# Scaling and normalising on VectorE instead of GpSimd behind the last attention, and one transpose step earlier

## The chip, the core and the metric

The kernel runs on one core of a Trainium2 chip. A core has TensorE (matrix products into PSUM), VectorE, ScalarE and GpSimd (elementwise work), SyncE (which issues most DMAs here) and 16 DMA engines. Each engine works through its own queue of instructions in order and waits on semaphores for the others. TensorE's clock is granted at one of two levels, 2.4 GHz (shown as 1.00 in the profile) or 1.2 GHz (0.50).

The metric is the device time of one execution in microseconds (us), as the median over runs. The kernel before takes 3367.97 us (three runs, 3364.2 to 3370.55).

## What is computed

One pre-norm cross-attention layer with an MLP, on 16 batches of 512 queries by 256 channels, with 1601 context rows each, 16 heads of 16 channels, all in float32. Cut to what matters:

```
qn = layer_norm(Q) * ln_q_g + ln_q_b
q, k, v = qn @ Wq + bq, KV @ Wk + bk, KV @ Wv + bv      (split into 16 heads)
ctx = softmax(q k^T / sqrt(16)) v
x = Q + (ctx @ Wo + bo)
h = layer_norm(x) * ln_ff_g + ln_ff_b
return x + silu(h @ W1 + b1) @ W2 + b2
```

## The kernel before

Each batch is worked in four quarters of four heads. The loops over batches and quarters are the same on all engines (`walk`): a prologue, four quarters per batch, and an epilogue. Within a quarter the order of every engine is written out by hand in strings (`TENSOR`, `SCALAR`, `VECTOR`). While the attention of batch b runs, the part behind the attention of batch b-1 (output projection, layer norm, MLP) is spread between its pieces. For the last batch nothing is left to spread it into, so it runs alone, in the epilogue. All that the change touches lies there.

The epilogue's steps, for two halves of 256 queries (hf 0 and 1):

- ScalarE copies the last quarter's sums out of PSUM (`copy_group`, o_sb). VectorE inverts the denominators in two stages (`invert_denominators`, ending at L1037 with denom). GpSimd multiplies and adds (`scale_group`, L671 and L672), which completes attT.
- TensorE projects each half with Wo (L1209, "wo"). VectorE adds the result to resid (L931) and takes mean and variance and a first guess of 1/sqrt (`take_moments`, L908 to L923).
- GpSimd refines the guess in three rounds of four operations on 128x2 elements (L630 to L633, a Newton iteration) and writes h with two operations on 128x256 (L635): `normalise_sum`. Then it adds the MLP's last bias to resid (`add_mlp_bias`, L660).
- TensorE transposes h (L1212, "h"), ScalarE scales it into hT (L745), TensorE multiplies by W1 in four steps per half (L1216, "w1"), and ScalarE reads each step with four operations (L751, L752). VectorE finishes the SiLU (L968). TensorE multiplies by W2 (L1220, "w2"), VectorE adds (L931), and SyncE issues the stores.

The list `LATE` is the order of TensorE's steps in the epilogue. ScalarE's order (`LATE_ACT`: its h and w1 steps) and VectorE's (`LATE_DVE`: wo and w2) are cut from it, and the semaphore counts are positions in these lists. The PSUM banks of h and w1 steps turn through a ring of three (`LATE_RING`), so a step may begin when ScalarE has read the step three places ahead of it in LATE_ACT. A step w1 also waits until the hT of its half is written.

Each float32 product is two matmul instructions in the trace: a w1 step of four products shows as x8.

Of the kernel before, what the change touches and what calls it, by code (L numbers as in the profile page):

```python
# [32 lines left out]
ALU = mybir.AluOpType  # L33
# [3 lines left out]
B, LQ, D = 16, 512, 256  # L37
# [88 lines left out]
def kept(q, keep):  # L126
# [16 lines left out]
LATER = BEFORE + sum(map(len, FIRST)) - PER_BATCH  # L143


LATE = ([("wo", 0), ("wo", 1), ("h", 0)] + [("w1", (0, m)) for m in range(4)] + [("h", 1)]
        + [("w1", (1, m)) for m in range(4)] + [("w2", (hf, i)) for hf in range(2) for i in range(2)])
LATE_ACT = [step for step in LATE if step[0] in ("h", "w1")]
LATE_DVE = [step for step in LATE if step[0] in ("wo", "w2")]
LATE_RING = 3  # L150
# [104 lines left out]
def xattn_kernel(nc, x, ctx, wq, bq, wk, bk, wv, bv, wo, bo, w1, b1, w2, b2, gq, cq, gf, cf, out):  # L255
    with ExitStack() as stack:
        def sb(name, shape, dt=F32):
            return stack.enter_context(nc.sbuf_tensor(name, shape, dt))

        def sem(name):  # L260
            return stack.enter_context(nc.semaphore(name))
# [39 lines left out]
        o_sb = sb("o_sb", [P, LQ])  # L301
        denom = sb("denom", [P, LQ])
# [3 lines left out]
        attT = sb("attT", [P, 2, LQ])  # L306
        stats = sb("stats", [P, QT, 6])
        moments = sb("moments", [P, QT, 2])
        rstd, half_var, newton = (sb(n, [P, QT]) for n in ("rstd", "half_var", "newton"))
        resid = [sb(f"resid{i}", [P, 2, D]) for i in range(2)]  # L310
# [20 lines left out]
        hT_of, ffT_of, h_of = [hT, late_hT], [ffT, late_ff], [h_nat, late_h]  # L331
# [40 lines left out]
        h_guessed = sem("h_guessed")  # L372
# [17 lines left out]
        inverted = sem("inverted")  # L390
        att_ready = sem("att_ready")
# [6 lines left out]
        h_ready = sem("h_ready")  # L398
# [18 lines left out]
        def per_quarter(n, b, q, more):  # L417

            return b * (4 * n) + (n * q + more)
# [183 lines left out]
        def _(pool):  # L603
# [16 lines left out]
            def follow(ins):  # L620

                seq.inc(ins)
                wait_apart(pool, pool_seq, seq.value)

            def normalise(src, dst, tiles, ready, first=0):

                y, v, t = (m[:, first:first + tiles] for m in (rstd, half_var, newton))

                for _ in range(3):
                    follow(nc.gpsimd.tensor_tensor(t, y, y, ALU.mult))  # L630
                    follow(nc.gpsimd.tensor_tensor(t, t, v, ALU.mult))
                    follow(nc.gpsimd.tensor_scalar(t, t, 1.5, None, ALU.add))
                    follow(nc.gpsimd.tensor_tensor(y, y, t, ALU.mult))  # L633
                for n in range(tiles):
                    last = nc.gpsimd.tensor_scalar(dst[:, n, :], src[:, n, :], moments[:, first + n, 0:1],  # L635
                                                   rstd[:, first + n:first + n + 1],
                                                   ALU.subtract, ALU.mult)
                last.then_inc(ready, 1)
# [6 lines left out]
            def normalise_sum(b, hf, late=0):  # L645

                pool.wait_ge(h_guessed, b * 2 + (hf + 1))
                normalise(resid[hf], h_of[late], 2, h_ready, 2 * late)

            def add_output_bias(b, hf):  # L650

                pool.wait_ge(resid_landed[hf], b * 16 + 16)
                nc.gpsimd.tensor_tensor(resid[hf][:, :, :], resid[hf][:, :, :],
                                        bo_row[:, :].unsqueeze(1).broadcast_to((P, 2, D)),
                                        ALU.add).then_inc(resid_ready, 1)

            def add_mlp_bias(b, hf):

                pool.wait_ge(h_ready, b * 2 + (hf + 1))
                nc.gpsimd.tensor_tensor(resid[hf][:, :, :], resid[hf][:, :, :],  # L660
                                        b2_row[:, :].unsqueeze(1).broadcast_to((P, 2, D)),
                                        ALU.add).then_inc(mlp_biased, 1)

            def scale_group(b, q):


                pool.wait_ge(inverted, per_quarter(1, b, q, 1))
                if q % 2 == 0:
                    nc.gpsimd.tensor_tensor(attT[:, q // 2, :], o_sb[:, :], denom[:, :], ALU.mult).then_inc(att_ready, 1)  # L669
                else:  # L670
                    follow(nc.gpsimd.tensor_tensor(o_sb[:, :], o_sb[:, :], denom[:, :], ALU.mult))  # L671
                    nc.gpsimd.tensor_tensor(attT[:, q // 2, :], attT[:, q // 2, :], o_sb[:, :], ALU.add)\  # L672
                        .then_inc(att_ready, 1)
# [49 lines left out]
            def epilogue(start):  # L723
                for hf in range(2):
                    add_output_bias(B - 1, hf)
                scale_group(B - 1, 3)
                for hf in range(2):
                    normalise_sum(B - 1, hf, hf)
                    add_mlp_bias(B - 1, hf)

            walk(pool, prologue, quarter, epilogue, [(seq, POOL_SEQ_PER_BATCH)])
# [2 lines left out]
        def _(act):  # L734
# [20 lines left out]
            def late_step(n, kind, arg):  # L755

                act.wait_ge(late_ready, LATE.index((kind, arg)) + 1)
                hf = arg if kind == "h" else arg[0]
# [135 lines left out]
        def _(dve):  # L894
            seq = Tally(dve_seq)

            def link(ins):

                seq.inc(ins)
                dve.wait_ge(dve_seq, seq.value)  # L900

            def take_moments(src, tiles, stage, guessed, free, first=0):


                y, v = (m[:, first:first + tiles] for m in (rstd, half_var))
                if stage == 0:
                    for n in range(tiles):
                        seq.inc(nc.vector.bn_stats(stats[:, first + n, :], src[:, n, :]))  # L908
                elif stage == 1:

                    for semaphore, value in free:
                        wait_apart(dve, semaphore, value)

                    wait_apart(dve, dve_seq, seq.value)
                    for n in range(tiles):
                        seq.inc(nc.vector.bn_aggr(moments[:, first + n, :], stats[:, first + n, :]))
                else:
                    dve.wait_ge(dve_seq, seq.value)
                    link(nc.vector.tensor_scalar(v, moments[:, first:first + tiles, 1], EPS, None, ALU.add))

                    link(nc.vector.tensor_scalar(y.bitcast(I32), v.bitcast(I32), -0.5, float(0x5F3759DF),
                                                 ALU.mult, ALU.add))
                    nc.vector.tensor_scalar(v, v, -0.5, None, ALU.mult).then_inc(guessed, 1)  # L923
# [21 lines left out]
            def late_sum(kind, arg):  # L945

                hf = arg if kind == "wo" else arg[0]
                dve.wait_ge(late_ready, LATE.index((kind, arg)) + 1)
                if kind == "wo":
# [7 lines left out]
            def late_moments(hf):  # L957

                dve.wait_ge(late_added, LATE_DVE.index(("wo", hf)) + 1)
                for stage in range(STAGES):  # L960
                    take_moments(resid[hf], 2, stage, h_guessed, [] if hf else [(h_ready, (B - 1) * 2)], 2 * hf)
# [61 lines left out]
            def invert_denominators(b, q, stage):  # L1023

                blocks = denom[:, :].rearrange("p (c r) -> p c r", r=32)
                if stage == 0:

                    dve.wait_ge(o_copied, per_quarter(1, b, q, 1))  # L1030
                    seq.inc(nc.vector.transpose(denom[:, :], o_sb[:, :]))
                else:

                    dve.wait_ge(dve_seq, seq.value)
                    link(nc.vector.reciprocal(inverse[:, :, 1], blocks[:, :, DH - q % 2]))
                    first = 1 - q % 2
                    nc.vector.transpose(denom[:, :].rearrange("p (c e r) -> p c e r", e=2, r=DH),  # L1037
                                        inverse[:, :, first:first + 2].unsqueeze(3).broadcast_to((P, LQ // 32, 2, DH)))\
                        .then_inc(inverted, 1)
# [54 lines left out]
            def quarter(b, q, start, steps):  # L1094
# [4 lines left out]
                for what in VECTOR[q]:  # L1099
# [28 lines left out]
                    else:  # L1128
                        step = next(sums if what == "a" else adds)
                        if step:  # L1130
                            add_step(b - 1, start, *step)

            def epilogue(start):
                for stage in range(2):
                    invert_denominators(B - 1, 3, stage)
                for hf in range(2):
                    late_sum("wo", hf)
                    late_moments(hf)
                for kind, arg in LATE_ACT:
                    if kind == "w1":  # L1140
                        late_silu(*arg)
                for kind, arg in LATE_DVE[2:]:
                    late_sum(kind, arg)
# [4 lines left out]
        def _(pe):  # L1148
# [203 lines left out]
            def epilogue(start):  # L1352
# [4 lines left out]
                pe.wait_ge(side_read, step_value(start, -1))  # L1357
                for kind, arg in LATE:
                    todo = products(kind, arg)
# [26 lines left out]
```

## Time and profile before

| what | value |
|---|---|
| median of three runs | 3367.97 us |
| profiled execution, device time | 3365.9 us |
| its span, first to last instruction | 3364.1 us |
| mean granted TensorE clock over the span | 0.988 |
| end of the last attention's sums (ScalarE's copy begins) | 3308.68 us |
| epilogue, from there to the end of the span | 55.4 us |

The profiled execution was some 2 us shorter than the median of the runs. Times in rows are us from the span's start. A row of the chain or the timeline gives start, duration, engine, and what it is; `x8` counts merged instructions, and brackets give the engine's idle time before it and what ended it.

### The profile page before, as it was taken

The page shows a single profiled execution, that of the slowest core. Times are in us where ns is not written, and L with a number is a line of the kernel's source. Part 1 is how long each engine was busy: PE and PEld are TensorE (multiplying, and loading weights), DVE is VectorE, ACT ScalarE, POOL GpSimd, SP SyncE. Part 2 cuts the span into 40 slices and gives each one's busy share as a digit, 9 for nine tenths or more (in the row PEclk, how much of TensorE's full clock was granted, in tenths as well). Part 3 has the DMA queues.
Part 4 walks back from the last instruction along what each step waited for, and adds up shares of the span by engine and source line. Part 5 has one row for each costly group of instructions (what it writes and reads, how often), then busy time and mean ns, then how long its engine had stood idle before and what let it go on. Part 6 is the DMA issues. An engine that isn't in the chain of part 4 may idle for free.

```text
span 3364.1 us, 51841 instructions
## 1 busy us (share of the span) xinstructions
PE 3274.1 (97%) x19204; PEld 1599.7 (48%) x19204; DVE 2598.1 (77%) x4741; ACT 2165.5 (64%) x2731; POOL 974.0 (29%) x1341
## 2 busy tenths in 40 slices
PE   5899999999999999999999999999999999999987
PEld 2344444554445455444554445455444554445435
DVE  5787878777887877778777887877878787887761
ACT  1466667666666666667666666666666666666754
POOL 4132324213342232324213332232324223332202
PEclk7899999999999999999999999999999999999998
DMA  5322222322223331232322222331222322222200
GB/s 105 58 46 49 39 52 52 59 53 37 49 46 54 60 58 36 40 52 52 58 53 37 48 46 53 60 58 37 41 52 49 59 52 37 50 45 40 46 7 13
DMA packets 201789, 162.93 MB, mean 48 GB/s; under 512 B 142912, under 2 KB 182848, under 8 KB 198464
## 3 DMA queue, kind: packets, MB, share of 16 engines
q1 hardware_dynamic: 200384, 158.89, 26.3%
q8 instruction: 152, 2.49, 0.3%
q10 hardware_dynamic: 1152, 0.72, 0.1%
q14 instruction: 101, 0.83, 0.1%
HBM read 46.43 MB, written 8.39 MB: 16 GB/s over the span
## 4 chain that ended last, share of the span: by engine, by line
PE 80%; SPq 13%; DVE 3%; DMA 2%; issue 1%; ACT 1%; POOL 0%; ACTq 0%; DVEq 0%
PE o_ps L1286 19%; PE rows_ps L1252 18%; PE scores L1267 18%; SPq L443 8%; PE side L1220 6%; PE side L1197 5%; PE side L1216 5%; PE side L1205 4%; SPq L491 3%; DVE chunk_max L1051 2%; PE side L1201 2%; DMA x_nat<-in_x 1%; SPq L514 1%; PE side L1209 1%; DMA q_stack<-q_parts 1%
## 5 line engine op out<-in xcount | busy, mean ns | idle before, releaser
L1051 DVE TENSOR_REDUCE chunk_max<-rows_ps 128x1 f32<-128x512 f32 (+1 forms) x3328 | 2108.4, 666 | 596.3 <-PE rows_ps L1252 580.2
L839 ACT ACTIVATE probs<-scores 128x1024 f32<-128x1024 f32 (+1 forms) x1664 | 1633.1, 1020 | 732.8 <-PE scores L1267 615.4
L1252 PE MATMUL rows_ps<-k_stack,q_stack 96*128 96x512 bf16 (+1 forms) x4096 | 1140.4, 337 | 32.2 <-DVE chunk_max L1051 23.2
L1267 PE MATMUL scores<-q_stack,k_stack 99*128 99x512 bf16 (+1 forms) x3328 | 991.2, 380 | 7.2 <-ACT probs L839 5.6
L1286 PE MATMUL o_ps<-probs,v_sb 128*32 128x512 f32 x6656 | 809.3, 600 | 0.2 <-ACT o_sb L828 0.2
L1252 PEld LDWEIGHTS rows_ps<-k_stack,q_stack 96*128 96x128 bf16 x4096 | 342.7, 97 | 673.1 <-DVE chunk_max L1051 437.3
L1267 PEld LDWEIGHTS scores<-q_stack,k_stack 99*128 99x128 bf16 (+1 forms) x3328 | 321.4, 99 | 372.9 <-issue 63.0
L1286 PEld LDWEIGHTS o_ps<-probs,v_sb 128*32 128x32 f32 x6656 | 170.8, 109 | 408.2 <-issue 347.0
L671 POOL TENSOR_TENSOR o_sb<-o_sb,denom 128x512 f32<-128x512 f32 x32 | 40.7, 1271 | 1089.8 <-DVE denom L1037 1089.8
L1220 PE MATMUL side<-w_sb,ffT 128*128 128x256 f32 x960 | 266.7, 381 | 0.2 <-DVE ffT L984 0.2
L1216 PE MATMUL side<-hT,w_sb 128*128 128x256 f32 x968 | 266.4, 380 | 0.0
L1205 PEld LDWEIGHTS side<-wv_sb,ctxT 128*128 128x128 f32 x1612 | 230.4, 188 | 49.9 <-issue 12.9
L1205 PE MATMUL side<-wv_sb,ctxT 128*128 128x128 f32 x1612 | 236.6, 275 | 0.0
L1197 PE MATMUL side<-ctxT,wk_sb 128*128 128x512 f32 x496 | 207.0, 513 | 0.0
L1216 PEld LDWEIGHTS side<-hT,w_sb 128*128 128x128 f32 x968 | 183.0, 190 | 50.0 <-issue 0.2
L1220 PEld LDWEIGHTS side<-w_sb,ffT 128*128 128x128 f32 x960 | 180.0, 190 | 53.0 <-issue 1.1
L630 POOL TENSOR_TENSOR newton<-rstd 128x2 f32<-128x2 f32 (+1 forms) x144 | 40.8, 283 | 500.3 <-DVE half_var L923 492.7
L669 POOL TENSOR_TENSOR attT<-o_sb,denom 128x512 f32<-128x512 f32 x32 | 42.0, 1311 | 419.2 <-DVE denom L1037 419.2
L615 POOL TENSOR_TENSOR rest<-whole,k_parts 128x512 f32<-128x512 f32 x124 | 117.2, 945 | 158.7 <-ACT k_parts L804 149.8
L810 ACT ACTIVATE ffT<-side,half_b 128x256 f32<-128x256 f32 x240 | 100.7, 472 | 76.1 <-PE side L1216 74.3
L616 POOL TENSOR_TENSOR k_parts<-whole,k_parts 128x512 bf16<-128x512 f32 x124 | 124.0, 1000 | 0.0
L984 DVE SCALAR_TENSOR_TENSOR ffT<-tanh_sb,ffT 128x512 f32<-128x512 f32 x120 | 105.3, 877 | 22.3 <-ACT tanh_sb L818 22.3
(125 smaller groups left out, 2051.4 us busy)
## 6 DMA issues: line engine op xcount, KB each, us to landing
k_stack<-k_parts SPq DMA_DIRECT2D x768, 50.0 KB, 2.2
k_stack<-k_stack SPq DMA_DIRECT2D x192, 200.1 KB, 5.6
ctx_blocks<-in_ctx SPq DMA_DIRECT2D x188, 128.0 KB, 3.1
q_stack<-q_stack SPq DMA_DIRECT2D x192, 64.0 KB, 3.4
q_stack<-q_parts SPq DMA_DIRECT2D x756, 16.0 KB, 1.8
x_nat<-in_x SPq DMA_DIRECT2D x16, 512.0 KB, 4.0
resid<-in_x SPq DMA_DIRECT2D x32, 256.0 KB, 3.4
out<-resid SPq DMA_DIRECT2D x32, 256.0 KB, 2.3
```

The source lines that it names most:

```text
L443: queue.dma_start(dst[16 * slot:16 * slot + 16, h, :], src[16 * h:16 * h + 16, part, :])\
L615: seq.inc(nc.gpsimd.tensor_tensor(rest[:, 0:w], src, first, ALU.subtract))
L616: seq.inc(nc.gpsimd.tensor_tensor(second, src, first, ALU.subtract))
L839: nc.scalar.activation(probs[0:rows, probs_of(b, q, t), 2 * LQ * pair:2 * LQ * (pair + 1)], scores[0:rows, 2 * LQ * pair:2 * LQ * (pair + ...
L1051: nc.vector.tensor_reduce(dst, src, AX.X, ALU.max).then_inc(rows_read, 1)
L1197: ins = nc.tensor.matmul(side[:, 0:width(arg)], wk_sb[:, j, P * s:P * (s + 1)], ctxT[:, j, CHUNK * arg:CHUNK * arg + width(arg)], start=(j ...
L1205: ins = nc.tensor.matmul(side[0:rows, P * t:P * (t + 1)], ctxT[:, j, P * i:P * i + rows], wv_sb[:, j, P * s:P * (s + 1)], start=(j == 0), ...
L1216: ins = nc.tensor.matmul(side[:, QH * i:QH * (i + 1)], w1_sb[:, j, P * m:P * (m + 1)], hT_of[hf][:, j, :], start=(j == 0), stop=(j == KC - 1))
L1220: ins = nc.tensor.matmul(side[:, 0:D], ffT_of[hf][:, j, P * t:P * (t + 1)], w2_sb[:, j, :], start=(j == 0), stop=(j == FM - 1))
L1252: last = nc.tensor.matmul(rows_ps[:, m % 2, d0:d0 + w], q_stack[s][0:STACK, h, P * t:P * (t + 1)], k_stack[s][0:STACK, h, k0:k0 + w], star ...
L1267: ins = nc.tensor.matmul(scores[0:keys_in(t), LQ * j:LQ * (j + 1)], k_stack[s][:, h, P * t:P * t + keys_in(t)], q_stack[s][:, h, :], start ...
L1286: last = nc.tensor.matmul(o_ps[32 * j:32 * j + 32, :], v_sb[q // 2][0:rows, t, col:col + 32], probs[0:rows, probs_of(b, q, t), LQ * j:LQ * ...
```

## The change

GpSimd's `scale_group` and `normalise_sum` are taken out of the epilogue, and VectorE gets the same operations as `late_scale` and `late_normalise`. Each operation that depends on the one before goes through `link`, which waits for VectorE's own semaphore. `late_normalise(0)` stands ahead of the second half's sum and moments in VectorE's queue. GpSimd keeps the two bias additions, now behind VectorE's h. In LATE, the step h of the second half moves in front of the first half's last w1 step; the banks of these two steps swap with it.

```diff
-LATE = ([("wo", 0), ("wo", 1), ("h", 0)] + [("w1", (0, m)) for m in range(4)] + [("h", 1)]
+LATE = ([("wo", 0), ("wo", 1), ("h", 0)] + [("w1", (0, m)) for m in range(3)] + [("h", 1), ("w1", (0, 3))]
...
-                scale_group(B - 1, 3)
                 for hf in range(2):
-                    normalise_sum(B - 1, hf, hf)
                     add_mlp_bias(B - 1, hf)
...
+            def late_scale():
+
+                dve.wait_ge(inverted, per_quarter(1, B - 1, 3, 1))
+                link(nc.vector.tensor_tensor(o_sb[:, :], o_sb[:, :], denom[:, :], ALU.mult))
+                nc.vector.tensor_tensor(attT[:, 1, :], attT[:, 1, :], o_sb[:, :], ALU.add).then_inc(att_ready, 1)
+
+            def late_normalise(hf):
+
+                y, v, t = (m[:, 2 * hf:2 * hf + 2] for m in (rstd, half_var, newton))
+                dve.wait_ge(h_guessed, (B - 1) * 2 + (hf + 1))
+                for _ in range(3):
+                    link(nc.vector.tensor_tensor(t, y, y, ALU.mult))
+                    link(nc.vector.tensor_tensor(t, t, v, ALU.mult))
+                    link(nc.vector.tensor_scalar(t, t, 1.5, None, ALU.add))
+                    link(nc.vector.tensor_tensor(y, y, t, ALU.mult))
+                for n in range(2):
+                    last = nc.vector.tensor_scalar(h_of[hf][:, n, :], resid[hf][:, n, :], moments[:, 2 * hf + n, 0:1],
+                                                   rstd[:, 2 * hf + n:2 * hf + n + 1], ALU.subtract, ALU.mult)
+                last.then_inc(h_ready, 1)
+
             def epilogue(start):
                 for stage in range(2):
                     invert_denominators(B - 1, 3, stage)
+                late_scale()
                 for hf in range(2):
                     late_sum("wo", hf)
                     late_moments(hf)
+                    late_normalise(hf)
```

VectorE's queue in the epilogue, from the inverted denominators to the second half's moments, before:

```order
L1037 STREAM_TRANSPOSE denom<-inverse 128x512
L931 TENSOR_TENSOR resid<-scores,resid 128x512
L908 BN_STATS stats<-resid 128x6 x2
L916 BN_AGGR moments<-stats 128x2 x2
L919 TENSOR_SCALAR half_var<-moments 128x2
L921 TENSOR_SCALAR rstd<-half_var 128x2
L923 TENSOR_SCALAR half_var<-half_var 128x2
L931 TENSOR_TENSOR resid<-scores,resid 128x512
```

The same queue now, up to the first round of the iteration (lines 1134 and 1135 are `late_scale`, 1142 to 1145 one round of `late_normalise`):

```order
L1035 STREAM_TRANSPOSE denom<-inverse 128x512
L1134 TENSOR_TENSOR o_sb<-o_sb,denom 128x512
L1135 TENSOR_TENSOR attT<-attT,o_sb 128x512
L929 TENSOR_TENSOR resid<-scores,resid 128x512
L906 BN_STATS stats<-resid 128x6 x2
L914 BN_AGGR moments<-stats 128x2 x2
L917 TENSOR_SCALAR half_var<-moments 128x2
L919 TENSOR_SCALAR rstd<-half_var 128x2
L921 TENSOR_SCALAR half_var<-half_var 128x2
L1142 TENSOR_TENSOR newton<-rstd 128x2
L1143 TENSOR_TENSOR newton<-newton,half_var 128x2
L1144 TENSOR_SCALAR newton<-newton 128x2
```

The two scaling operations stand between the inversion and the first sum, and the first half's iteration stands where the second half's sum stood.

Still VectorE, now, the end of that iteration's third round and what follows it (L1147 writes h):

```order
L1144 TENSOR_SCALAR newton<-newton 128x2
L1145 TENSOR_TENSOR rstd<-rstd,newton 128x2
L1147 TENSOR_SCALAR h_nat<-resid,moments,rstd 128x256 x2
L929 TENSOR_TENSOR resid<-scores,resid 128x512
L906 BN_STATS stats<-resid 128x6 x2
```

The second half's sum and moments come behind twelve small operations and the two that write h; its own iteration follows them in the same way.

TensorE's queue in the epilogue, from the first half's h to W2, before (hT and h_nat are the first half's, probs holds the second half's h and hT):

```order
L1212 MATMUL scores<-ident,h_nat 128x128 x4
L1216 MATMUL scores<-hT,w_sb 128x256 x4
L1216 MATMUL side<-hT,w_sb 128x256 x4
L1216 MATMUL scores<-hT,w_sb 128x256 x8
L1212 MATMUL side<-ident,probs 128x128 x4
L1216 MATMUL scores<-probs,w_sb 128x256 x8
L1216 MATMUL side<-probs,w_sb 128x256 x4
```

And now:

```order
L1232 MATMUL scores<-ident,h_nat 128x128 x4
L1236 MATMUL scores<-hT,w_sb 128x256 x4
L1236 MATMUL side<-hT,w_sb 128x256 x4
L1236 MATMUL scores<-hT,w_sb 128x256 x4
L1232 MATMUL scores<-ident,probs 128x128 x4
L1236 MATMUL side<-hT,w_sb 128x256 x4
L1236 MATMUL scores<-probs,w_sb 128x256 x8
```

The second half's transposes stand one w1 step earlier, and one step of the first half now stands between them and the second half's first w1 step. ScalarE's reads of these steps move in the same way.

## Rows read from the trace of the kernel before

**Rows 1.** The page's head and its row of TensorE's busy time.

```profile
span 3364.1 us, 51841 instructions
...
PE 3274.1 (97%) x19204; PEld 1599.7 (48%) x19204; DVE 2598.1 (77%) x4741; ACT 2165.5 (64%) x2731; POOL 974.0 (29%) x1341
```

**Rows 2.** Chain that ended last, first pause: start us, us, what.

```profile
3310.33 0.72 DVE denom L1037
...
3311.12 1.27 POOL o_sb L671
...
3312.46 1.27 POOL attT L672
...
3313.86 3.76 PE scores L1209 x8
```

**Rows 3.** The same chain, second pause and the first w1 steps.

```profile
3319.92 0.18 DVE half_var L923
...
3323.61 2.45 POOL h_nat L635 x2
...
3326.10 1.13 PE scores L1212 x4
...
3328.33 3.78 PE scores L1216 x8
3332.11 1.80 PE side L1216 x8
```

**Rows 4.** Timeline of all engines, 3306 to 3340 us: start, us, engine, operation, idle.

```profile
3306.31 1.27 POOL L653 TENSOR_TENSOR resid<-resid,bo_row 128x512 f32<-128x512 f32 x1 [9.49 <-DMA resid<-in_x]
...
3333.31 1.27 POOL L660 TENSOR_TENSOR resid<-resid,b_row 128x512 f32<-128x512 f32 x1
...
3333.75 1.37 DVE L968 SCALAR_TENSOR_TENSOR ffT<-tanh_sb,ffT 128x512 f32<-128x512 f32 x1 [11.36 <-ACT tanh_sb L752]
...
3335.55 0.69 DVE L968 SCALAR_TENSOR_TENSOR ffT<-probs,ffT 128x512 f32<-128x512 f32 x1 [0.43 <-ACT probs L752]
3335.68 0.47 ACT L751 ACTIVATE ffT<-scores,half_b 128x256 f32<-128x256 f32 x1 [0.16 <-PE scores L1216]
...
3337.40 0.47 ACT L751 ACTIVATE ffT<-scores,half_b 128x256 f32<-128x256 f32 x1 [0.16 <-PE scores L1216]
...
3340.03 3.69 PE L1216 MATMUL scores<-probs,w_sb 128*128 128x256 f32 x16 [2.23 <-ACT probs L745]
```

**Rows 5.** Timeline of VectorE, sums and moments of the epilogue.

```profile
3317.65 0.69 DVE L931 TENSOR_TENSOR resid<-scores,resid 128x512 f32<-128x512 f32 x1 [6.61 <-PE scores L1209]
3318.38 0.75 DVE L908 BATCH_NORM_STATS2 stats<-resid 128x6 f32<-128x256 f32 x2
...
3319.52 0.17 DVE L919 TENSOR_SCALAR half_var<-moments 128x2 f32<-128x2 f32 x1
3319.72 0.17 DVE L921 TENSOR_SCALAR rstd<-half_var 128x2 int32<-128x2 int32 x1
...
3357.57 0.42 DVE L931 TENSOR_TENSOR resid<-o_ps,resid 128x256 f32<-128x256 f32 x1 [3.03 <-PE o_ps L1220]
```

**Rows 6.** Source line 1063, small tensor operations of VectorE: ns min/median/max.

```profile
L1063 DVE TENSOR_TENSOR neg_max<-neg_max,neg_parts x128: 174/174/1158, 97.8 to 3260.2; 128x16 f32<-128x16 f32 x128
```

**Rows 7.** Timeline of the prologue: a GpSimd memset and VectorE beside it.

```profile
24.66 21.59 POOL L695 MEMSET k_stack<- 3x12808 bf16 x2
...
39.00 7.40 DVE L1085 TENSOR_SCALAR probs<-denom,bv_col 128x128 f32<-128x128 f32 x2
```

**Rows 8.** Stretches: us, busy PE PEld DVE ACT POOL, granted clock, DMA.

```profile
3308.68:3313.86 5.18, 0.00 (x0) 0.03 (x1) 1.68 (x3) 0.58 (x1) 2.52 (x2) 0.79 0.00 0
3313.86:3317.63 3.77, 3.77 (x9) 3.05 (x10) 0.00 (x0) 0.00 (x0) 0.00 (x0) 0.50 0.02 4
...
3319.85:3326.10 6.25, 0.00 (x0) 0.00 (x1) 2.33 (x10) 0.00 (x0) 4.85 (x14) 0.66 0.00 0
...
3337.80:3340.03 2.23, 0.00 (x2) 0.03 (x1) 0.86 (x2) 2.08 (x6) 0.00 (x0) 1.00 0.00 0
```

## The prediction

> **What bounds the kernel now.** I read the head of the page first: TensorE is busy for 97% of the span [rows 1], so over the loop nothing but less TensorE work would help, and the change removes none. It touches only the epilogue, the last 55 us. There I followed the chain that ended last through its pauses, the places where TensorE stands still. Three belong to this change. In the first, the chain leaves VectorE's inversion at 3311.05 (3310.33 plus 0.72), goes through two GpSimd operations, and TensorE starts at 3313.86 [rows 2]. In the second it leaves VectorE's guess at 3320.10, goes through GpSimd's iteration and its two operations that write h, and TensorE starts at 3326.10 [rows 3]. In the third TensorE idles 2.23 us before the second half's first w1 step, released by ScalarE's hT [rows 4]. Then I asked for the granted clock in the pauses and after [rows 8]: in the first two it falls, and the work behind them runs at half speed. Everything outside these places is taken as unchanged. VectorE's and GpSimd's loops hold the same instructions; only their epilogues differ.
>
> **Part 1, the scaling.** Removed from the path: 3313.86 - 3311.05 = 2.81 us. Added: two VectorE operations on 128x512 with both inputs in SBUF. The nearest row is the SiLU operation, 0.69 us undisturbed [rows 4], and VectorE's gap between linked operations is 0.03 (0.17 long, 0.20 apart [rows 5]). So 2 x 0.69 + 2 x 0.03 + 0.05 for the release of TensorE = 1.49, a gain of **1.3 us**. All of it lies on the path: TensorE, ScalarE and GpSimd have nothing else to do there. VectorE's queue holds nothing in between that is due earlier.
>
> **Part 2, the normalising.** Removed: 3326.10 - 3320.10 = 6.00 us, of which 3.51 is the iteration up to 3323.61 and 2.45 writing h [rows 3]. Added: twelve linked operations on 128x2. VectorE's operations of that shape stand 0.20 apart [rows 5], and its small two-input operations also take 0.174 at the median [rows 6], so 12 x 0.20 = 2.4. Then two operations that write 128x256 from SBUF with a scalar per row. No undisturbed row shows that form. Its bounds are two small operations (2 x 0.17 = 0.34) and two additions of this size (2 x 0.42 = 0.84); I take the nearest row, the two statistics operations, which read the same resid from SBUF in 0.75 [rows 5]. With 0.05 for the release that is 3.2, a gain of **2.8 us** (2.7 to 3.2).
>
> The Trainium skill (VectorE: DVE Perf Modes, Mode 2×_2P) says that an operation with one tensor source in SBUF can take two float32 elements per cycle. By that, an estimate from the slope between 0.42 and 0.69 gives 0.28 for each, and the sum would gain 0.2 us more. No undisturbed row here shows which holds.
>
> The same edit puts VectorE's second sum, moments and iteration behind the first h. The second half's h is due when TensorE ends the third w1 step, where ScalarE starts reading it at 3335.68 [rows 4]: 9.6 us behind the first half's release. VectorE needs 2.45 for sum to guess (3317.65 to 3320.10 [rows 3, 5]) and 3.2 for the rest, 5.7 together. So 3.9 us cover it. If TensorE ran at full clock throughout, the due time would come 2.5 us earlier (half of 1.13, and 3.78 against 1.80 [rows 3]) and 1.4 would be left. GpSimd's bias additions (1.27 each) now follow VectorE's h. They are due before W2's sums, more than 10 us later, and cost nothing.
>
> **Part 3, the earlier transposes.** ScalarE is what TensorE waits for in the third pause. It starts its reads of the third and fourth w1 steps at 3335.68 and 3337.40, 1.72 apart [rows 4], and comes to the second half's h only behind both. Moved in front of the fourth step, the h read begins one such read earlier, and so does hT: a gain of **1.7 us** of the 2.23. The fourth step's products (about 1.8 us) fill TensorE while ScalarE works on h; about half a microsecond of pause stays. The delayed ScalarE read of the fourth step delays nothing: its bank is wanted again two steps later, and its SiLU only by W2, four steps later. SyncE's queue is not touched; both stores stay behind the last sums.
>
> **Part 4, the clock.** Work behind the first two pauses ran at the lower level: the first Wo half took 3.76, at 0.50 [rows 2, 8], the transposes 1.13 and the first w1 step 3.78, where the next w1 step of the same size took 1.80 [rows 3]. Against full level that is 1.96 + 0.56 + 1.98 = 4.5 us on the path. The pauses shrink from 5.18 to 3.9 and from 6.25 to 3.45. The pause of 2.23 left the level up (1.00), and in the two long ones the mean of 0.79 and 0.66 means that it held for 3.0 and 2.0 us before it fell [rows 8]. The new pauses outlast both, so I expect it to fall again and most of the cost to stay. Bounds: 4.5 regained if it holds in both, 1.8 lost if one more w1 step runs at the lower level. I take a fifth of the cost back, **0.9 us**.
>
> **The sum.** 1.3 + 2.8 + 1.7 + 0.9 = 6.7 us. Against the profiled execution's own 3365.9 us this gives 3359.2; that execution was 2.1 us under the median of the runs, and against the median, 3367.97, it gives **3361.3 us**. That is 0.199% less, and 0.2% (6.7 us) is about what a measurement of this kernel can tell from no change; so the forecast stands on the bound itself.
>
> **The rivals.**
>
> *The level holds in the shorter pauses.* For it: 2.23 us did no harm [rows 8], and the second new pause is nearer to that than to 6.25. Against: the level fell 2.0 us into one pause. One of the two pauses saved gains 2.0 to 2.5 beyond the first three parts, both 4.5: 3357.6 to 3360.
>
> *The third pause stays.* If ScalarE's read of h still ends as late as before (h written late by VectorE, or the fourth step's read in front again), part 3 is worth nothing: 6.7 - 1.7 = 5.0, 3363.0 us. Against it speak the 3.9 us of cover and the order, in which h now stands ahead on TensorE and ScalarE alike.
>
> *GpSimd blocks VectorE.* VectorE's SiLU operation that began 0.44 us behind a GpSimd addition took 1.37 instead of 0.69, and in the prologue two operations of the very form that now writes h stood until GpSimd's memset ended at 46.25 [rows 4, 7]. In the new order that could strike the scaling, if GpSimd's bias addition for the second half ran beside it: up to 1.3 us back, a gain of 5.4 and 3362.6 us. Against: that addition waits for a load and was over at 3307.58 [rows 4], 3.5 us before the scaling begins. The other bias additions stand beside the second half's sum and moments, under the cover worked out above. The Trainium skill (SBUF — State Buffer, Who interferes with whom) names this a lock on a port pair that the two engines share, under which the later instruction waits for the whole of the earlier one; rows 4 agree, as the SiLU ran from the GpSimd addition's end, 3334.58, in about its normal time.
>
> *The clock stays down; slower.* If the chopped work behind the new pauses does not raise the level until W2, all w1 steps run at the lower one: seven more than before at 1.96 each, 13.7 us, against 5.8 gained by the first three parts: 3375.8 us. It outweighs the gain from the third further step on. Against: in the old run the level was back by the second w1 step [rows 3], and in the new order the w1 steps follow each other with less pause, not more.
>
> **How the numbers follow.** Forecast 0.67, level holds 0.18, third pause stays 0.06, GpSimd blocks 0.06, clock stays down 0.03. Faster by over 0.2%: half of the forecast (0.33) and nearly all of the first rival (0.16), 0.49. Slower by over 0.2%: the last rival, 0.03. Within 0.2%: the rest, 0.48. The range runs from both pauses saved (3357.6) to the first three parts less one more slow w1 step (3367.97 - 5.8 + 1.8 = 3364.0), the latter widened by 1.5 for the scatter of the runs, which lie 3.8 under and 2.6 over their median: 3357.5 to 3365.5.
>
> **What would show it.** The chain should go from the inversion to TensorE in about 1.5 us and from the guess to the transposes in about 3.2, with no GpSimd in it; the pause before the second half's first w1 step should be near 0.5 us with ScalarE's hT as its releaser; the granted clock behind the first two pauses should read 0.50 again. Wrong would be: VectorE's two operations that write h longer than 0.84, the pause still at 2.2, a w1 step of 3.8 us in the second half, or a difference in the loop before 3308 us.

## The result, and the profile after

The changed kernel takes 3359.39 us (median of 10 runs, 3352.19 to 3364.7) against 3367.58 for the kernel before (10 runs, 3362.89 to 3371.35) on the same chip; the ratio is 0.9975, with a 95% interval of 0.9967 to 0.9983. That is faster by 8 us where 6.7 were forecast, and 1.9 us under the forecast time of 3361.3. Two later comparisons, told below, gave ratios of 0.9988 and 0.9992, so the first one stands on the lucky side of the same gain.

The profiled execution took 3362.1 us. The head of its page answers to [rows 1]:

```profile
span 3360.2 us, 51841 instructions
...
PE 3275.9 (97%) x19204; PEld 1600.8 (48%) x19204; DVE 2605.1 (78%) x4771; ACT 2165.6 (64%) x2731; POOL 960.8 (29%) x1311
```

Thirty VectorE instructions more and thirty GpSimd instructions fewer; TensorE has as much to do as before. The chain that ended last, in the epilogue of the changed kernel (start us, us, what), answers to [rows 2, 3]:

```profile
3309.93 0.59 ACT o_sb L826
...
3311.58 0.72 DVE denom L1035
...
3312.32 0.70 DVE o_sb L1134
...
3313.05 0.70 DVE attT L1135
...
3313.89 3.77 PE scores L1229 x8
...
3319.95 0.18 DVE half_var L921
...
3322.86 0.42 DVE h_nat L1147
...
3323.32 1.13 PE scores L1232 x4
...
3325.54 3.78 PE scores L1236 x8
3329.32 2.12 PE side L1236 x8
...
3335.83 3.69 PE scores L1236 x16
...
3356.83 0.42 DVE resid L929
```

GpSimd is gone from the chain. From the inversion's end (3312.30) to TensorE it takes 1.59 us instead of 2.81, from the guess (3320.13) to the transposes 3.19 instead of 6.00. Inside the latter stretch, the first of the twelve small operations and the two that write h, from the timeline:

```profile
3320.15 0.16 DVE L1142 TENSOR_TENSOR newton<-rstd 128x2 f32<-128x2 f32 x1
...
3322.53 0.73 DVE L1147 TENSOR_SCALAR h_nat<-resid,moments,rstd 128x256 f32<-128x256 f32 x2
```

Of the kernel before, two rows that were not shown frame its epilogue, ScalarE's last copy and VectorE's last addition:

```profile
3308.68 0.59 ACT o_sb L828
...
3361.03 0.42 DVE resid L931
```

So the epilogue from that copy to that addition took 52.35 us before and takes 46.90 now: 5.45 us less. The copy itself began 1.25 us later in the second trace, though the loop ahead of it has the same instructions. This measure, from copy to addition, leaves the loop out, and the experiments are read by it.

Four stretches of the changed kernel (us, busy PE PEld DVE ACT POOL, granted clock): the second pause, the first w1 step, the second, and the third pause. They answer to [rows 8].

```profile
3320.47:3323.32 2.85, 0.00 (x1) 0.01 (x1) 2.47 (x14) 0.00 (x0) 0.00 (x0) 0.97 0.00 0
3325.54:3329.32 3.78, 3.78 (x9) 3.06 (x10) 2.70 (x15) 0.00 (x0) 0.55 (x1) 0.50 0.01 2
3329.32:3331.44 2.12, 2.12 (x10) 1.78 (x9) 0.48 (x1) 1.57 (x4) 0.71 (x1) 0.84 0.00 0
3335.33:3335.83 0.50, 0.00 (x1) 0.03 (x1) 0.17 (x1) 0.50 (x2) 0.00 (x0) 1.00 0.00 0
```

The third pause is 0.50 us instead of 2.23. The second is even shorter than forecast, 2.85 instead of 3.45, but only because it begins later: the second Wo half ended 2.81 us after the first (2.22 before), with the clock low for longer, and nothing on the path waited for it. The clock fell in this pause all the same: the transposes still took 1.13 and the first w1 step 3.78, and part of the second w1 step ran low too (2.12 instead of 1.80). The cost of the clock did not shrink at all.

### The profile page after: what moved, and what is told of

Same layout as the page of the kernel before. It is cut to its first block, busy times and chain, and to the rows that moved or that the text cites. A ratio compares the mean times of both kernels' runs of the same rounds, so it can differ in the third digit from the quotient of the medians.

```text
span 3360.2 us, 51841 instructions
## 1 busy us (share of the span) xinstructions
PE 3275.9 (97%) x19204; PEld 1600.8 (48%) x19204; DVE 2605.1 (78%) x4771; ACT 2165.6 (64%) x2731; POOL 960.8 (29%) x1311
## 4 chain that ended last, share of the span: by engine, by line
PE 83%; SPq 10%; DVE 3%; DMA 1%; issue 1%; ACT 1%; ACTq 0%; DVEq 0%
PE o_ps L1306 20%; PE rows_ps L1272 19%; PE scores L1287 18%; PE side L1240 6%; SPq L443 6%; PE side L1236 5%; PE side L1217 5%; PE side L1225 4%; SPq L491 3%; DVE chunk_max L1049 2%; PE side L1221 2%; PE side L1229 1%; DMA x_nat<-in_x 1%; SPq L514 1%; PE side L1211 0%
```

## The experiments

**Theory A**: each of the three parts shortens its own pause, by 5.8 us together, all on the path; the clock behind the first two pauses costs what it did; and what the whole time does beyond that is the loop's scatter. In the first expectations put on record (the second run of the changed kernel, below) theory A had that remainder as the clock, and theory B as the loop; with the last batch of runs theory A took over the loop. The rivals: the remainder, or most of the gain, is the clock (the latter is theory C below), a part comes back in another pause, or GpSimd blocks VectorE.

**Each part alone.** The scaling alone is the kernel before with this edit, GpSimd's normalising and the order of the steps left in place:

```diff
-                scale_group(B - 1, 3)
...
                     invert_denominators(B - 1, 3, stage)
+                late_scale()
```

> The kernel before with only the scaling on VectorE; GpSimd normalises, the steps stand in the old order. Read from the profile, since one time cannot tell 1.3 us. Theory A (each part shortens its own pause and no other): first pause 4.0 us instead of 5.2, second 6.25 and third 2.23 as before; from ScalarE's last copy to the end 1.2 us less than before, 54.2, if the clock takes the same course. Rival (the gain comes back in a later pause): 55.4 as before.

The three kernels with one part alone, and the two kernels after them, are read from one trace each. Four of the five ran once (3362.07 to 3367.04 us), and a single time cannot tell 1 to 3 us. The chain in the epilogue of this one:

```profile
3310.59 0.59 ACT o_sb L827
...
3314.56 3.77 PE scores L1229 x8
...
3332.80 2.25 PE side L1236 x8
...
3362.16 0.43 DVE resid L930
```

From copy to addition 51.57 us, 0.78 less than before. The first pause gave its 1.2 us (3.97 from copy to TensorE instead of 5.18); 0.45 went to the second w1 step, which ran partly low (2.25 against 1.80). From the copy to the end of the span it is 54.6 where theory A said 54.2. The difference is that clock; no other pause grew (5.99 from the guess to the transposes, 6.00 before).

The normalising alone:

```diff
-                    normalise_sum(B - 1, hf, hf)
                     add_mlp_bias(B - 1, hf)
...
                     late_moments(hf)
+                    late_normalise(hf)
```

> The kernel before with only the normalising on VectorE; GpSimd scales, the steps stand in the old order. Theory A: first pause 5.2, second 3.5 instead of 6.25, third 2.23: from the last copy to the end 2.8 us less than before, 52.6, with the clock as before. Rival (VectorE, now with both halves' iterations in its queue, is late with the second half's h): the third pause grows above 2.23.

The chain, then from its timeline the second half's first w1 step with TensorE's idle time before it:

```profile
3312.09 0.59 ACT o_sb L827
...
3323.34 0.18 DVE half_var L922
...
3326.71 0.67 PE scores L1232 x4
...
3328.48 3.64 PE scores L1236 x8
...
3360.96 0.42 DVE resid L930
```

```profile
3339.96 3.69 PE L1236 MATMUL scores<-probs,w_sb 128*128 128x256 f32 x16 [2.22 <-ACT probs L744]
```

From the guess's end (3323.52) to the transposes 3.19, as in the full change, and the third pause is 2.22: the rival of a late second half falls. The epilogue is 48.87 us, 3.48 less than before. That is the 2.81 of the pause and 0.67 of clock: in this execution the level stood through the whole second pause (3.44 us at a granted clock of 1.00) and through the transposes (0.67 instead of 1.13), and fell just before the w1 step, which took 3.64. So a shorter pause can give a little of the clock back; in the changed kernel it did not.

The order alone:

```diff
-LATE = ([("wo", 0), ("wo", 1), ("h", 0)] + [("w1", (0, m)) for m in range(4)] + [("h", 1)]
+LATE = ([("wo", 0), ("wo", 1), ("h", 0)] + [("w1", (0, m)) for m in range(3)] + [("h", 1), ("w1", (0, 3))]
```

> The kernel before with nothing but the second half's h in front of the first half's last w1 step; GpSimd still scales and normalises. Theory A: the third pause goes from 2.23 to 0.5, the others stay at 5.2 and 6.25; 1.7 us less than before, 3365.9 us. Rival (h of the second half, written by GpSimd, comes too late for the earlier place): the pause moves in front of the transposes, no gain, 3367.6 us.

The chain's two ends, and the third pause from the timeline:

```profile
3313.57 0.59 ACT o_sb L828
...
3364.01 0.42 DVE resid L931
```

```profile
3343.01 2.18 PE L1216 MATMUL scores<-probs,w_sb 128*128 128x256 f32 x9 [0.50 <-ACT probs L745]
```

The pause is 0.50 and the epilogue 50.44 us, 1.91 less than before (1.73 of pause, the rest a first w1 step of 3.65 and a second one of 1.73). The whole time shows nothing of it: 3365.63 us, ratio 1.0, interval 0.9988 to 1.0011. A gain of 1.7 us is less than half of what this interval spans on either side.

The three pauses, each shortened alone, add up to 1.21 + 2.81 + 1.73 = 5.75 us. The epilogues add up to 6.17, the clock having come out differently each time.

**The cover of the second half.** The iteration of the second half alone was doubled:

```diff
-                for _ in range(3):
+                for _ in range(3 + 3 * hf):
```

> The changed kernel with six rounds of the iteration instead of three for the second half only (2.4 us more on VectorE). If the second half's h has over 2.4 us of cover, as worked out from the rows (3.9): third pause 0.5 us as in the changed kernel, transposes not delayed, the same time from the copy to the last addition. If the cover is smaller: TensorE pauses before the second half's transposes by what is missing.

VectorE's second h and the products around it, from the timeline:

```profile
3331.15 0.73 DVE L1147 TENSOR_SCALAR probs<-resid,moments,rstd 128x256 f32<-128x256 f32 x2
...
3333.75 0.60 PE L1232 MATMUL scores<-ident,probs 128*128 128x128 f32 x4
...
3336.58 3.69 PE L1236 MATMUL scores<-probs,w_sb 128*128 128x256 f32 x16 [0.50 <-ACT probs L743]
```

The second h is done at 3331.88, still 1.9 us ahead of its transposes, and the pause stays 0.50. From copy to addition it took 46.81 us against 46.90. With the 2.4 us that were added, the cover is 4.3 us where 3.9 were worked out.

**GpSimd beside the scaling.** GpSimd's second bias addition was held back until the inversion is done:

```diff
                 for hf in range(2):
+                    if hf:
+                        pool.wait_ge(inverted, per_quarter(1, B - 1, 3, 1))
                     add_output_bias(B - 1, hf)
```

> The changed kernel, with GpSimd's bias addition for the second half held back until VectorE's inversion is done, so that it runs beside the scaling. If GpSimd blocks VectorE: the second scaling operation takes 0.69 plus up to 1.27 us and the first pause is 5.1 to 5.3 us instead of 4.0. If the two run side by side: 0.69 each and 4.0.

From the timeline (start us, us, engine, operation, idle before):

```profile
3312.36 0.69 DVE L1136 TENSOR_TENSOR o_sb<-o_sb,denom 128x512 f32<-128x512 f32 x1
3312.41 1.77 POOL L653 TENSOR_TENSOR resid<-resid,bo_row 128x512 f32<-128x512 f32 x1 [14.32 <-DVE denom L1037]
3313.09 1.63 DVE L1137 TENSOR_TENSOR attT<-attT,o_sb 128x512 f32<-128x512 f32 x1
```

Each stretched the other: the first scaling operation, which began before GpSimd's addition, kept its 0.69; the addition took 1.77 instead of 1.27, and the second scaling operation 1.63 instead of 0.69. TensorE's pause grew from 4.03 to 4.98 us. The epilogue grew by 0.32 only, to 47.22, as the w1 steps behind the second pause took 3.54 and 1.73 in this execution instead of 3.78 and 2.12. So the third rival's mechanism is real, at 0.95 us; in the changed kernel it does not occur, since the addition is over before the scaling begins. The Trainium skill (SBUF — State Buffer, Who interferes with whom) says that the engine which starts first keeps the shared ports for its whole instruction. The trace agrees: the addition ends at 3314.18, half a microsecond later than alone, and the second scaling operation ends 0.54 us behind it.

**The clock.** Throwaway products keep TensorE busy in its pauses. They write a PSUM bank that W2 overwrites later. In the changed kernel:

```diff
+                def fill(n):
+                    for _ in range(n):
+                        nc.tensor.matmul(rows_ps[:, 1, :], ident_bf[:, :], k_parts[:, 0, 0:CHUNK], start=True, stop=True)
+
+                fill(16)
                 for kind, arg in LATE:
+                    if (kind, arg) == ("h", 0):
+                        fill(11)
                     todo = products(kind, arg)
```

> The changed kernel with 16 throwaway products of 512 columns in TensorE's first pause and 11 in the second (into a PSUM bank that W2 overwrites). Theory A: the clock holds at 1.00, the first Wo half takes 1.8 us instead of 3.77, the transposes 0.5 instead of 1.13, the first w1 step 1.8 instead of 3.78: some 4.5 to 5 us less than the changed kernel, 3354.5 us, with less scatter. Theory B (the slow work behind the pauses is not the clock): the stretches stay at 3.8 us, no change, 3359.4 us.

The kernel before got the same lines with 21 and 25:

> The kernel before with 21 and 25 such products in its longer pauses. Theory A: 4.5 us less than before, 3363 us; the difference to the changed kernel with throwaway products is then the three pauses alone, 5.8 us. Theory C (most of the change's gain is the clock): the two kernels with throwaway products lie within 4 us of each other.

The chain of the changed kernel with fillings, then that of the kernel before with them:

```profile
3308.81 0.59 ACT o_sb L826
...
3320.36 0.67 PE scores L1232 x4
...
3322.13 3.55 PE scores L1236 x8
...
3352.79 0.42 DVE resid L929
```

```profile
3309.97 0.59 ACT o_sb L828
...
3358.18 0.42 DVE resid L931
```

The epilogue of the kernel before falls by 4.14 us, from 52.35 to 48.21, with no pause changed by more than 0.07: that is what the clock cost it. Its whole time shows nothing of it (3365.49 us, ratio 1.0, where 3363 was expected). In the changed kernel the fillings gave 2.92 us of the epilogue, where 4.5 to 5 were expected of the whole time, which came to 3360.57 us instead of 3354.5. The first w1 step still ran low: the eleven products end 1.58 us ahead of the transposes, and the level fell in the 1.10 us behind these, in which ScalarE scales them (mean clock 0.90). In the kernel before with fillings the same two gaps, 1.38 and 1.10 us, left the level up; what tells the two apart is open. So a third filling was added there:

```diff
                         fill(11)
+                    if (kind, arg) == ("w1", (0, 0)):
+                        fill(4)
```

> The changed kernel with throwaway products in the first two pauses (16 and 11) and 4 more behind the first half's transposes, while ScalarE scales them. Theory A: the clock then holds through, and the first w1 step takes 1.8 to 2.0 us instead of the 3.55 that it still took with fillings in the two pauses alone; from the last copy to the end 45.8 us instead of 47.4; 3359 us. Rival (the products filled in delay the real ones): the w1 step at 1.8 but the transposes or the step begin over 0.3 us later.

Stretches of that kernel: the first pause, the first Wo half, and the first w1 step.

```profile
3313.96:3317.86 3.90, 3.40 (x16) 1.36 (x16) 3.06 (x5) 0.59 (x1) 0.00 (x0) 1.00 0.00 0
3317.86:3319.87 2.01, 2.01 (x9) 1.80 (x10) 0.00 (x0) 0.00 (x0) 0.00 (x0) 1.00 0.00 0
3327.30:3329.29 1.99, 1.99 (x9) 1.78 (x10) 1.65 (x11) 0.00 (x0) 0.00 (x0) 1.00 0.00 0
```

The clock holds at 1.00 throughout, and the epilogue takes 42.42 us (the copy begins at 3313.99, the last addition at 3356.41): 4.48 less than the first trace of the changed kernel without fillings, and 4.12 and 4.17 less than the two others shown below. Against the kernel before with fillings it is 48.21 - 42.42 = 5.79 us, with the clock out of it on both sides. The three pauses alone are worth that. Theory C, by which most of the gain would be clock, falls by the traces. By the whole time the two kernels with two fillings lie 4.9 us apart (3365.49 and 3360.57), too near to theory C's 4 us to settle it.

**The whole time again.** The changed kernel was run twice more as it is, and the two kernels with fillings once more.

> The changed kernel once more, for its scatter. Theory A (the three shorter pauses are worth 5.8 us together, the rest of the measured 8.2 is TensorE's clock behind them, which comes out differently from execution to execution): the pauses are again 4.0, 3.5 and 0.5 us, and the time from ScalarE's last copy to the end differs from the 50.3 us of the first profile by up to 2.5 us, with the stretches at 0.50 longer or shorter by as much. Theory B (the rest comes from the loop): that time is 50.3 again within 0.3 us and the copy begins elsewhere.

> The changed kernel a third time, beside the two kernels with throwaway products, to see the whole time against the epilogue's. Theory A with scatter from the loop (the epilogue gains 5.5 to 5.8 us, and the time at which ScalarE's last copy begins moves by some us from execution to execution with the loop's clock): from the copy to the last addition 46.5 to 47 us, ratio to before 0.9983, and the time between 3358 and 3364. Rival (the change gains 8 us and the second measurement was the odd one): ratio 0.9975.

> The kernel before with throwaway products, again. From the copy to the last addition 48.2 us as in its first profile, 4.1 us less than before. If the whole time follows: ratio 0.9988. If the filling costs elsewhere what it gains here: 1.0 again.

> The changed kernel with the three fillings, again. From the copy to the last addition 42.4 us; ratio to before 0.997 (9.9 us less), 4 us under the changed kernel of the same call. If the clock's part does not reach the whole time: within 2 us of the changed kernel.

| kernel | copy to last addition, us | copy begins at, us | ratio to before, 95% interval |
|---|---|---|---|
| before | 52.35 | 3308.68 | 1 |
| changed, first | 46.90 | 3309.93 | 0.9975 (0.9967 to 0.9983) |
| changed, second | 46.54 | 3314.81 | 0.9988 (0.9978 to 0.9999) |
| changed, third | 46.59 | 3309.17 | 0.9992 (0.998 to 1.0003) |
| before, two fillings | 48.21 | 3309.97 | 1.0 (0.9991 to 1.001) |
| before, two fillings, again | 48.19 | 3308.28 | 0.9988 (0.9979 to 0.9997) |
| changed, two fillings | 43.98 | 3308.81 | 0.9986 (0.9976 to 0.9996) |
| changed, three fillings | 42.42 | 3313.99 | 0.9976 (0.9965 to 0.9987) |
| changed, three fillings, again | 42.41 | 3298.97 | 0.9967 (0.9954 to 0.9979) |

The ratios are not quotients of the medians, which for the changed kernel were 3362.89 against 3365.27 us in the second comparison and 3360.95 against 3365.93 in the third. The epilogue repeats within 0.4 us, so the clock behind the pauses does not carry the scatter, as theory A of the second run had it. What scatters is the time at which the epilogue begins: 3298.97 to 3314.81, behind a loop with the same instructions. The change does not move it one way: four traces with the old operations in the epilogue begin it between 3308.28 and 3313.57 (before, before with fillings twice, and the order alone), six of the changed kernel, with and without fillings, between 3298.97 and 3314.81. The three intervals of the changed kernel have 0.9980 to 0.9983 in common, a gain of 5.7 to 6.7 us, and the epilogue's 5.45 to 5.81 lies at the lower end of that. The first comparison's 8 us hold some 2.5 us of that scatter, and the third's 0.9992 errs the other way.

One place of the scatter can be seen in the last batch, from the third quarter's copy to the fourth's, in the kernel before and in the changed one:

```profile
3231.43:3276.34 44.91, 38.39 (x226) 14.75 (x226) 23.45 (x42) 31.05 (x40) 2.57 (x2) 1.00 0.02 7
```

```profile
3229.99:3279.05 49.06, 42.84 (x226) 15.94 (x226) 23.47 (x42) 31.30 (x41) 2.58 (x2) 0.90 0.02 6
```

The stretch with the same 226 products took 4.15 us longer where the granted clock's mean was 0.90 instead of 1.00. The second trace of the changed kernel has 46.57 and 0.96 there. Others of the loop's differences lie in the opening and in the first quarter of a batch; what sets them was not followed up, nor was the loop of the last batch filled.

The kernel with three fillings is the fastest of all in its epilogue, by 4.1 to 4.5 us against the changed kernel, with products whose results nobody uses. Timed side by side on one chip, it took 3353.58 us (5 runs) against 3360.95 for the changed kernel (11 runs). Its ratio in the other comparison (0.9976) is that of the changed kernel's first (0.9975), so by time alone its lead is less sure than by the trace.

## Why the prediction was right, and where it was not

The time lay in the range, 1.9 us from the forecast, and the sign was right. The paths and the three pauses came out as described; that the time came so near to the sum is in part luck, as the clock's term missed and the loop's scatter filled its place. The chances of faster and of no change stood almost even, since the forecast was on the bound; the first comparison came out on the faster side of it, the two later ones inside.

- Part 1, the scaling: 1.3 us forecast, 1.22 in the trace. The two operations took 0.69 each as the SiLU row said. The release of TensorE was 0.14 instead of 0.05.
- Part 2, the normalising: 2.8 forecast, 2.81 measured. The twelve operations stand 0.20 apart. The two that write h took 0.73 together, against the 0.75 taken from the statistics row. Each is 0.41 long, like an addition of that size with two inputs, and they overlap. The Trainium skill's two elements per cycle (VectorE: DVE Perf Modes, Mode 2×_2P) would have given 0.28 each, by the prediction's estimate; this trace does not show it.
- The cover of the second half: 3.9 us worked out, 4.3 by the doubled iteration.
- Part 3, the transposes: 1.7 forecast, 1.73 measured, with 0.50 of pause left, released by ScalarE as described.
- Part 4, the clock, is the term that missed: "I take a fifth of the cost back, 0.9 us". The changed kernel regained between -0.3 us (first trace: second w1 step 2.12) and nothing (second and third: the stretches of before again). The step behind it, that a shorter pause lets part of the work run at full level, did not hold here: the second pause shrank to 2.85 us, and the level, which had stood through a pause of 2.23, fell all the same. By the prediction's own working from the means, it held for 2.7, 1.9 and 2.1 us of that pause in the three traces. With the normalising alone it stood through 3.44 us of pause and gave 0.67 back. So the old pauses' 3.0 and 2.0 us were no limits, and what decides stays open. The bound for the whole cost, 4.5 us, was somewhat high: 4.14 in the kernel before and 4.12 to 4.48 in the changed one, by the fillings. It took 1.80 and 0.57 for a step and the transposes at full level, where with fillings the first Wo half took 2.01, the transposes 0.67 and the first w1 step 1.99.
- "Everything outside these places is taken as unchanged": true of the instructions, and not of one execution's time. The loop moved by up to 16 us between traces. A difference in the loop before 3308 us was named as a sign of being wrong, and it came (the copy began 1.25 us later); it is scatter, which the same kernel shows by itself. The three parts without the clock term, 5.8 us, are what the traces hold (5.79 with the clock held); the sum of 6.7 was 0.9 to 1.2 too high against the epilogue's 5.45 to 5.81, and the first measured 8 us were higher still through the loop.

Of the rivals, the level holding did not come in the changed kernel, the third pause went as forecast, and GpSimd's block occurs only when it is arranged. The clock staying down until W2 was not seen in any trace.

## What to carry to other kernels

Where a chain of small dependent operations holds up TensorE, price it by its pitch (from the start of one to the start of the next), not its length: here 0.29 us a step on GpSimd and 0.20 on VectorE, and every step counts in full when no other work is there. A tail outside the loop is judged by the trace from a fixed event to the end, since the loop's scatter hid gains of 2 to 4 us in the whole time. A pause made shorter does not surely bring the clock back; filling all three gaps with throwaway products did, and in the epilogue was worth some three quarters of what the whole change was (4.1 to 4.5 against 5.45 to 5.81 us).

## What the runs showed of the hardware that was not expected

- TensorE's clock fell in a pause of 2.85 us in the changed kernel, stood through one of 2.23 us in the kernel before and through one of 3.44 us with the normalising alone, and with two fillings fell in the 1.10 us behind the transposes. The pause's length alone did not decide it.
- VectorE and GpSimd delayed each other in one exchange: 0.69, then 1.77 instead of 1.27, then 1.63 instead of 0.69.
- Identical loop code began its epilogue anywhere between 3298.97 and 3314.81 us, with 4.15 us of difference in one quarter of the last batch at a mean clock of 0.90 against 1.00.
